# A two-part transformer kernel on eight cores: another split of the tokens, a folded tile, and a new order of steps

## The diff under test

The early core's tile 0 now begins 64 tokens ahead of the sequence (those 64 rows are masked), so it holds tokens -64 to 319 and delivers 320; the late core holds 128 to 511 and delivers the last 192. The late core needs the keys and values of the 32 tokens ahead of its first tile in layer 0: a fourth, quarter-size tile (the edge, 32 tokens, tile index 3) goes through the first attention, and its keys and values are made once, in steps `edge_*`. From layer index 2 on, only the second half of tile 0 has queries, scores and feed-forward; from layer index 3 on, only that half has keys and values. Such a half tile is folded: 64 tokens by 1,024 columns are put in one bank as 128 partitions by 512, so a step that ran in two pieces runs in one. `TURN` lists the steps of three units (a layer) in one turn, with its lag in layers and a tile for each; all orders are new. Late and early cores run the same program.

```diff
+def folded(m, j):
+    return m % OWN == 0 and m // OWN >= 2 + j
+def rows_of(m):
+    return slice(64, P) if folded(m, 0) else slice(0, P)
+def pieces(m, j):
+    return (2 * j,) if folded(m, j) else (2 * j, 2 * j + 1)
+def takes(kind, m, i):
+    if kind in ("qk", "rope", "rotate"):
+        return i in pieces(m, i // 2)
+    if kind in ("v", "move_v"):
+        return i == 0 or not folded(m, 1)
+    if kind in ("scores", "max", "shift", "exp", "sum", "over", "probs", "values"):
+        return i == 1 or not folded(m, 0)
+    if kind.startswith("edge"):
+        return m == 0
+    return True
...
 TURN = {
     "tensor": [
-        ("values", 3, 1), ("values", 3, 0), ("rope", 2, 1), ("rope", 2, 0), ("out_w", 3, 0), ("rope", 2, 3),
-        ("f_shift", 3, 0), ("rope", 2, 2), ("qk", 1, 2), ("scores", 2, 1), ("f_turn", 3, 0), ("gate", 3, 0),
-        ("value", 3, 0), ("scores", 2, 0), ("down", 3, 0), ("v", 1, 0), ("x_turn", 0, 0), ("v", 1, 1),
-        ("qk", 0, 0), ("probs", 2, 1), ("qk", 0, 3), ("probs", 2, 0), ("qk", 0, 1),
+        ("rope", 2, 2, 2), ("qk", 1, 0, 0), ("qk", 1, 0, 1), ("scores", 2, 2, 1), ("f_turn", 2, 1, 0), ("v", 1, 0, 1),
+        ("gate", 2, 1, 0), ("value", 2, 1, 0), ("scores", 2, 2, 0), ("down", 2, 1, 0), ("v", 2, 2, 0),
+        ("x_turn", 1, 1, 0), ("v", 1, 0, 0), ("qk", 1, 1, 3), ("qk", 1, 1, 2), ("probs", 2, 2, 1), ("qk", 1, 1, 1),
+        ("edge_kv", 0, 0, 0), ("probs", 2, 2, 0), ("qk", 1, 1, 0), ("values", 2, 2, 1), ("values", 2, 2, 0),
...
-    return [(kind, n - lag, i) for n in range(min(lags), UNITS + max(lags)) for kind, lag, i in turn
-            if 0 <= n - lag < UNITS]
+    steps = [(kind, OWN * (n - lag) + t, i) for n in range(min(lags), DEPTH + max(lags)) for kind, lag, t, i in turn
+             if 0 <= n - lag < DEPTH]
+    return [step for step in steps if takes(*step)]
...
+                elif kind == "edge_kv":
+                    tr.emptied(pe, "edge_turn", m, i)
+                    pe.wait_ge(sems["ld_w"][0], 16)
+                    tr.free(pe, kind, m, i)
+                    for k in range(2):
+                        for g in range(4):
+                            at = (1 + k) * INNER + g * HALF // 2
+                            last = nc.tensor.matmul(tr.bank(kind, m, i)[EDGE * g:EDGE * (g + 1),
+                                                                        k * HALF // 2:(k + 1) * HALF // 2],
+                                                    xT[:, 0, 0:EDGE], w[:, 0, at:at + HALF // 2],
+                                                    start=True, stop=True, skip_group_check=True)
+                    last.then_inc(tr.full, 1)
...
-                    nc.tensor.matmul(ring.bank(kind, m, i)[:], xT[:, l % 2, t * P:(t + 1) * P],
-                                     w[:, l % 2, c * HALF:(c + 1) * HALF], start=True, stop=True).then_inc(ring.full, 1)
+                    if folded(m, c // 2) or (kind == "v" and folded(m, 1)):
+                        both = w[:, l % 2, c * HALF:(c + 2) * HALF]
+                        for p in range(2):
+                            if kind == "v":
+                                dst, own = bank[64 * p:64 * p + 64], both[:, p * HALF:(p + 1) * HALF]
+                            else:
+                                dst = bank[64 * p:64 * p + 64].rearrange("p (k x) -> p k x", x=P)
+                                own = both.rearrange("p (k f x) -> p f k x", f=2, x=P)[:, p]
+                            last = nc.tensor.matmul(dst, xT[:, l % 2, at + 64:at + P], own, start=True, stop=True,
+                                                    skip_group_check=True)
+                        last.then_inc(ring.full, 1)
...
-                    for k, (f0, fn) in enumerate(FT):
-                        last = nc.tensor.matmul(tr.bank(kind, m, i)[0:fn, k * P:(k + 1) * P],
-                                                ffn[:, l % 2, first + f0:first + f0 + fn], xnT[:], start=True, stop=True)
+                    first, n = F_W1 + (FF if kind == "gate" else 0), P - rows_of(m).start
+                    for k, (f0, fn) in enumerate(FT):
+                        last = nc.tensor.matmul(tr.bank(kind, m, i)[0:fn, k * P:k * P + n],
+                                                ffn[:, l % 2, first + f0:first + f0 + fn], xnT[:, 0:n],
+                                                start=True, stop=True)
```

More of the change, by code:

```diff
@@ L73, in wait @@
     def wait(self, eng, m, i=0):
-        if m >= 0:
-            eng.wait_ge(self.sems[i], m + 1)
+        done = sum(self.counts(x, i) for x in range(m + 1))
+        if done:
+            eng.wait_ge(self.sems[i], done)
 class Ring:
@@ L87, in __init__, with last @@
                 self.place[key] = len(self.place)
+    def last(self, key):
+        while len(key) == 3 and key not in self.place and key[1] >= 0:
+            key = (key[0], key[1] - 1, key[2])
+        return self.place.get(key)
     def bank(self, *key):
@@ L100, in filled @@
     def filled(self, eng, *key):
-        if self.place.get(key) is not None:
-            eng.wait_ge(self.full, self.place[key] + 1)
+        at = self.last(key)
+        if at is not None:
+            eng.wait_ge(self.full, at + 1)
     def emptied(self, eng, *key):
-        eng.wait_ge(self.read(*key), self.place[key] // len(self.banks) + 1)
+        at = self.last(key)
+        if at is not None:
+            eng.wait_ge(self.reads[at % len(self.banks)], at // len(self.banks) + 1)
 def bcast(ap, n):
@@ L247, in _ @@
             rope_tables(nc, pool, big, sems, 0)
-            for t in range(OWN - 1):
-                pool.wait_ge(var2_ready, t + 1)
-                nc.gpsimd.tensor_tensor(rs2[:, t:t + 1], ve2[:, t:t + 1], half[:, t:t + 1], ALU.pow)
+            edge = consts[:, C_ROT_EDGE:].rearrange("p (i d) -> p i d", i=2)
+            nc.gpsimd.tensor_tensor(big["tab_edge"][:], edge,
+                                    big["rows"][:, 0, 2 * DH:4 * DH].rearrange("p (i d) -> p i d", i=2), ALU.mult)\
+                .then_inc(sems["tab_ready"], 1)
+            for n, t in enumerate(OUT_TILES[:-1]):
+                pool.wait_ge(var2_ready, n + 1)
+                own = slice(0, tokens(t))
+                nc.gpsimd.tensor_tensor(rs2[own, t:t + 1], ve2[own, t:t + 1], half[own, t:t + 1], ALU.pow)
         @block.scalar
@@ L395, in step @@
                     lr.filled(dve, kind, i)
[L396 to L400, removed]
+                    n = 8 if t < OWN else 4
+                    part = lr.bank(kind, i)[:, 0:n * NF].rearrange("p (h f) -> p h f", f=NF)
+                    nc.vector.tensor_reduce(m1[:, i, 0:n], part, AX.X, ALU.max).then_inc(q_max, 1)
+                    dve.wait_ge(q_max, Q_LOGITS.index(i) + 1)
+                    nc.vector.tensor_tensor(phi[:, i, 0:n * NF].rearrange("p (h f) -> p h f", f=NF), part,
+                                            bcast(m1[:, i, 0:n], NF), ALU.subtract).then_inc(lr.read(kind, i), 1)
                 elif kind == "head_max":
@@ L508, in step @@
                     lr.free(pe, kind, i)
-                    own = slice(64 * c, 64 * c + 64)
-                    nc.tensor.matmul(lr.bank(kind, i)[:], src[own, t * P:(t + 1) * P], att[own, A_RF:A_RF + HALF],
-                                     start=True, stop=True).then_inc(lr.full, 1)
+                    if kind == "q_logits" and t == OWN:
+                        for g in range(4):
+                            own, at = slice(64 * (g // 2), 64 * (g // 2) + 64), A_RF + (g % 2) * HALF // 2
+                            last = nc.tensor.matmul(lr.bank(kind, i)[EDGE * g:EDGE * (g + 1), 0:HALF // 2],
+                                                    src[own, t * P:t * P + EDGE], att[own, at:at + HALF // 2],
+                                                    start=True, stop=True, skip_group_check=True)
+                        last.then_inc(lr.full, 1)
+                    else:
+                        own = slice(64 * c, 64 * c + 64)
+                        nc.tensor.matmul(lr.bank(kind, i)[:], src[own, t * P:(t + 1) * P], att[own, A_RF:A_RF + HALF],
+                                         start=True, stop=True).then_inc(lr.full, 1)
                 elif kind == "q_turn":
-                    pe.wait_ge(phi_ready, i + 1)
+                    pe.wait_ge(phi_ready, Q_EXPS.index(i) + 1)
                     tr.free(pe, kind, i)
-                    for j in range(4):
+                    for j in range(4 if t < OWN else 2):
                         last = nc.tensor.transpose(tr.bank(kind, i)[:, j * P:(j + 1) * P],
@@ L581, in _, with table_of, moves @@
                 step(kind, i)
+def folded(m, j):
[14 more added lines that the diff above has]
+    return True
+def table_of(m, j):
+    l, t = divmod(m, OWN)
+    return (t - 1) % OWN if folded(l * OWN, j) else t
+def moves(m):
+    if folded(m, 1):
+        return 4
+    if folded(m, 0):
+        return 6
+    return 2 * (WPT + (m % OWN < OWN - 1))
 def load_qkv(sp, a, big, sems, l):
@@ new lines @@
```

(91 more changed lines are left out.)

405 lines of the change are left out of this document (275 added, 130 removed), and 3 rows, old and new, of the table TURN.

## What the kernel has to compute

```python
# x: (4, 512, 128); mod rows sa, ca, ga, sb, cb, gb come from c
h = layernorm(x) * (1 + ca) + sa
x = x + ga * random_feature_attention(h)        # 16 heads of 8, 64 features
h = layernorm(x) * (1 + cb) + sb
x = x + gb * stack(h)

def stack(x):
    for i in range(6):
        x = attn_layer(shift_tokens(x), Wqkv[i], q_scale[i], k_scale[i], Wo[i]) + x
        x = ffn_layer(shift_tokens(x), ln_g[i], ln_b[i], W1[i], b1[i], W2[i], b2[i]) + x
    return x

def attn_layer(x, Wqkv, qs, ksc, Wo):           # 16 heads of 64
    q, k, v = heads(x @ Wqkv)
    q, k = rotary(l2norm(q) * qs), rotary_inverse_scale(l2norm(k) * ksc)
    return local_attention(q, k, v) @ Wo        # windows of 32, each with the one before

def ffn_layer(x, g, bln, W1, b1, W2, b2):       # inner width 341
    a, gate = split((layernorm(x) * g + bln) @ W1 + b1)
    return a * gelu(gate) @ W2 + b2
```

## Baseline

| | before |
|---|---|
| median time | 420.31 us |
| profiled execution, its time | 420.04 us |
| its span, slowest core | 418.2 us |
| spans of the eight cores | 415.4 to 418.2 us |
| TensorE matmul busy | 366.0 us (88%) |
| TensorE weight load busy | 257.5 us (62%) |
| VectorE busy | 303.0 us (72%) |
| ScalarE busy | 311.4 us (74%) |
| GpSimd busy | 235.7 us (56%) |

### One profiled run, no edit

One profiled execution on the slowest core, in us unless ns is written; L12 is line 12 of the kernel. 1 busy time (PEld: TensorE's weight loads), 2 busy tenths in 40 slices (PEclk: granted clock), 3 DMA queues, 4 the chain that ended last, 5 costly groups with the idle time before them and its releaser, 6 DMA issues. The chain is left out here.

```text
span 418.2 us, 10809 instructions; the slowest of 8 cores (415.4 to 418.2 us)
## 1 busy us (share of the span) xinstructions
PE 366.0 (88%) x3912; PEld 257.5 (62%) x3912; DVE 303.0 (72%) x690; ACT 311.4 (74%) x579; POOL 235.7 (56%) x189
## 2 busy tenths in 40 slices
PE   3967659899999999999999999999999999988584
PEld 2335226667575767667676767667676767657463
DVE  2585696786878878786877878786877878782602
ACT  2574244979879897979879798978889797976532
POOL 7450166668465675648666657648468655645110
PEclk9989696999999999999999999999999999998967
DMA  6930030333053520444431636305363121303000
GB/s 136 337 141 0 2 92 9 87 139 89 8 153 137 178 75 21 101 153 106 128 82 49 206 78 148 88 2 131 133 155 112 40 61 44 102 2 97 7 2 6
DMA packets 16756, 38.03 MB, mean 91 GB/s; under 512 B 3264, under 2 KB 5056, under 8 KB 15936
## 3 DMA queue, kind: packets, MB, share of 16 engines
q1 hardware_dynamic: 16704, 37.34, 31.5%
HBM read 19.04 MB, written 0.20 MB: 46 GB/s over the span
## 5 line engine op out<-in xcount | busy, mean ns | idle before, releaser
L756 POOL TENSOR_TENSOR ts<-u 128x1024 f32<-128x1024 f32 x36 | 84.9, 2360 | 64.1 <-DVE u L926 63.7
L1025 PE MATMUL pH<-w,xT 128*128 128x512 f32 x144 | 76.8, 623 | 2.3 <-ACT xT L807 2.3
L761 POOL TENSOR_TENSOR ts<-ts,rs 128x1024 f32<-128x1024 f32 x36 | 67.7, 1902 | 10.9 <-DVE rs L916 10.9
L923 DVE TENSOR_TENSOR u<-pH,tab 128x512 f32<-128x512 f32 x72 | 49.5, 688 | 27.8 <-ACT sq L814 27.4
L767 POOL TENSOR_TENSOR pr<-pr,den 128x512 f32<-128x512 f32 x36 | 36.8, 1042 | 55.9 <-DVE den L951 55.9
L814 ACT ACTIVATE sq<-pH 128x512 f32<-128x512 f32 x72 | 42.4, 592 | 9.6 <-PE pH L1025 9.2
L926 DVE TENSOR_TENSOR u<-pH,tab 128x512 f32<-128x512 f32 x72 | 48.9, 680 | 0.0
L1034 PE MATMUL pT<-consts,ts 128*128 128x128 f32 x288 | 43.1, 285 | 4.8 <-POOL ts L761 4.8
L1071 PEld LDWEIGHTS pT<-pBD,vp 128*64 128x64 f32 x1152 | 37.9, 147 | 13.3 <-ACT pBD L863 13.3
L797 ACT ACT_TABLE_LOAD x35 | 44.9, 1283 | 0.6
L843 ACT ACTIVATE qBD<-pT 64x512 f32<-64x512 f32 x72 | 42.6, 591 | 3.4 <-PE pT L1034 2.4
(11 more groups left out here) (155 smaller groups left out, 612.2 us busy)
## 6 DMA issues: line engine op xcount, KB each, us to landing
vp<-vb SPq DMA_DIRECT2D x108, 128.0 KB, 2.4
w<-in_Wqkv SPq DMA_DIRECT2D x6, 1536.0 KB, 8.4
vp<-vb SPq DMA_DIRECT2D x60, 64.0 KB, 2.0
ffn<-in_ffn SPq DMA_DIRECT2D x6, 537.0 KB, 8.0
wo<-in_Wo SPq DMA_DIRECT2D x6, 512.0 KB, 6.4
rows<-in_rows SPq DMA_DIRECT2D x6, 192.0 KB, 5.8
consts<-in_consts SPq DMA_DIRECT2D x1, 384.0 KB, 9.5
att<-in_att SPq DMA_DIRECT2D x1, 320.0 KB, 6.4
```

What stands on the lines that cost most here:

```text
L756: nc.gpsimd.tensor_tensor(ts[:, i], u1[:, i], u2[:, i], ALU.add).then_inc(added[i], 1)
L761: nc.gpsimd.tensor_tensor(part, part, bcast(rs[:, i * H:(i + 1) * H], DH), ALU.mult)\
L923: nc.vector.tensor_tensor(u1[:, j, cols].rearrange("p (h d) -> p h d", d=DH), bank[:].rearrange("p (h d) -> p h d", d=DH), over_heads(tab[ ...
L1025: nc.tensor.matmul(ring.bank(kind, m, i)[:], xT[:, l % 2, t * P:(t + 1) * P], w[:, l % 2, c * HALF:(c + 1) * HALF], start=True, stop=True) ...
```

## Measured

The edit cost 1.3% of the run time.

The changed kernel takes 425.04 us (median; before, in the same comparison, 421.05 us): 1.013 times the time before, 95% interval 1.0102 to 1.0157. It is slower by a little more than 1%, where 407 us was forecast.

A forecast was written before the change was run, and what follows sets the result against it. The prediction took TensorE to bound the steady stretch: 420.3 us, less 19 us from folding tile 0, plus 6 us for the edge at the start, with the drain unchanged, gave 407 us, range 399 to 416.

The forecast's parts named there:

- TensorE bounds the layers: Steady stretch, 185 to 245 us: TensorE sets the pace, busy 57.32 of 60 us at full clock; ScalarE 51.62, VectorE 48.48.
- the edge costs 6 us at the start: Start: edge keys and values plus a quarter tile more through the first attention add 6 us, part hiding in gaps.
- the last tile's drain stays: End of the kernel: the drain keeps its length because the last tile is whole; no time saved or added.
- the one from 18 us of saved work to 19 us of saved time: Folded layers: 18 us less TensorE work over four layers counts as 19 us less time at the present 95% busy.
- 1.16 us a layer as saved for these scores: Folded layers, attention scores: dropping one half of tile 0's scores saves TensorE 1.16 us.
- The forecast's other side: Folded layers: skipped steps leave TensorE waiting on chains, 5% more idle, 18 us; about 425 us; no separate chance given.
- 4.1 to 4.6 us of TensorE a folded layer: Folded layers: rotary, scores, values, probability transposes and feed-forward save TensorE 4.6 us in three layers, 4.1 in one.
- The folded projections: Projections of folded tile 0: they still stream as many columns, so TensorE saves nothing there.
- The sixteen edge passes, put at 4.2 us: Start, edge keys and values: 16 passes of half width at 0.26 us each take 4.2 us on TensorE.

## Afterwards

### Why the prediction of 407 us was wrong

The forecast was: TensorE bounds the layers, folding tile 0 takes 18 us of its work away, which is 19 us of time at its 95% busy, the edge costs 6 us at the start, the last tile's drain stays; 420.3 - 19 + 6 = 407 us. Measured were 425.04 us against 421.05 us.

**The main cause: the work that the fold takes from TensorE came back as waiting, and the new order of steps makes whole layers longer.** The step that failed is the one from 18 us of saved work to 19 us of saved time: it took for granted that TensorE stays 95% busy in another order with half the steps of tile 0 gone. On core 0, whose clock is full in layers 1 to 4, TensorE is busy for 53.9 us and idle for 2.4 in a layer of the kernel before (56.3 us). In a folded layer of the changed kernel (54.7 us) it is busy for 49.8 us and idle for 5.0, which is 91% busy: 4.1 us less work gave 1.6 us less time.

Two runs show the parts. With whole tiles everywhere and the new order, the kernel took 440.66 us and a layer 59.1 us, at the same clock and with nearly the same matmuls: the new order alone costs 2.8 us a layer, 1.6 of them waiting. From there the fold takes 4.1 to 4.4 us off each of the layers 2 to 4. With the old order put back and the fold kept, the kernel took 428.53 us, and a folded layer 56.4 us, as long as a whole one: TensorE's busy time fell from 53.9 to 50.5 us a layer and its idle time rose from 2.4 to 5.9 us. So keeping the old order would not have saved the forecast.

One such wait can be placed. In both orders TensorE's list has half of tile 0's scores between the gate and the `down` step of tile 2, and a folded tile skips that half. With whole tiles TensorE waits 0.26 us there for the gate's product, with the fold 1.55 us, in either order; from the gate to `down` it is 3.1 us in all of them. The sum had counted 1.16 us a layer as saved for these scores.

**On the slowest core** of each kernel, which makes the time (core 3 after, core 2 before), layers 1 to 5 together took 281.6 us for 285.1: 3.4 us were gained where 19 were forecast. Layer 0 ended at 138.6 us for 130.3: 8.3 us were lost where 6 were forecast. On core 0, 5.9 us lost by the end of layer 0 and 0.8 in layer 1 were just repaid by 4.9 gained in layers 2 to 4 and 1.9 in layer 5.

**The forecast's other side** was 425 us, if skipped steps leave TensorE waiting on chains. Its mechanism is what came: idle time rose from 4% to 9% of a layer, near the 5% that it supposed. That its number came too is partly luck: it counted 18 us of waits in six layers of 60 us, and on core 0 they grew by 9.6 us over layers 1 to 4, of about 56 us each; the dearer start and the clock (below) made up the rest.

**TensorE bounds whole layers, not folded ones.** With much of the rotary, softmax and GpSimd work left out and no Gelu, a whole layer of the kernel before still took 55.9 us, 54.3 of them TensorE busy. With the same left out and the fold, TensorE still idles for 5.1 us a layer in the old order and 3.2 in the new one.

**The size of the saved work was near in sum, wrong in its parts.** Forecast were 4.1 to 4.6 us of TensorE a folded layer; measured were 53.9 - 49.8 = 4.1 us between the kernel before and the changed one, 3.4 us within the old order and 55.1 - 49.8 = 5.3 us within the new one. That the first agrees is partly luck. The folded projections were said to save nothing, since they stream as many columns, and they take half the time: in one folded layer the sixteen whole passes of the "pH" group (q and k) take 7.9 us and the eight folded ones 2.1 us.

```profile
L1300 PE MATMUL pH<-w,xT 128*128 128x512 f32 x16 | 7.9, 606 | 0.2 <-ACT xT L975 0.2
...
L1296 PE MATMUL pH<-w,xT 128*64 128x512 f32 x8 | 2.1, 606 | 0.0
```

That is 0.49 us for a pass of 128 columns of weights and 0.26 us for one of 64, though both stream 512 columns: the two halves of a folded bank run side by side. The Trainium skill, "TensorEngine Tiling (Array Packing)", section "Key Properties", says that different tiles of the array can load weights and multiply in parallel; the trace agrees, with passes that start in pairs 0.01 us apart and pairs 0.42 to 0.48 us apart.

**The start cost more than forecast on most cores, and for partly other reasons.** Layer 0 ended 5.9 us later on core 0 (137.0 for 131.1 us), against 6 us forecast, but 7.5 us later in the mean of the eight cores; with the old order put back it ended at 137.2 us in the mean, so most of this is not the new order. The sixteen edge passes, put at 4.2 us, were busy 1.9 us, as they start four at a time:

```profile
L1266 PE MATMUL pT<-w,xT 128*32 128x256 f32 x16 | 1.9, 634 | 0.5 <-ACT xT L981 0.5
```

On core 0 tile 0 enters the layers 4.0 us later (51.9 for 47.9 us), since the edge's steps on TensorE stand ahead of it from 49.2 to 51.9 us and the first attention is done 1.3 us later; the other 2.0 us are added within layer 0.

**The drain stayed only in part.** After the last step of the last tile 2.9 us follow in both kernels, and that tile ends 21.9 us after the one ahead of it, for 20.4 before. The whole last layer took 56.1 us for 58.0 us on core 0. The fold is not the reason: with whole tiles in the new order it took 56.2 us.

**The clock.** The forecast reckoned with one clock for all cores. Cores 0 and 1, with full clock in layers 1 to 4, ended at 417.5 us. On each of the other six the clock fell for a while to the lower of its two levels (1.2 of 2.4 GHz) in at least one of these layers, which then took 1.4 to 1.6 us more; they ended at 419.3 to 423.3 us, the slowest with two such layers. Core 2's layer 2, at a mean of 0.97, took 56.3 us with TensorE busy for 51.3, core 0's 54.7 us with 49.8. Before, no clock fell in layers 1 to 4, and the slowest core ended at 418.2 us. Why it fell is not settled. It fell there in the new order, with whole tiles too, and neither in the old order with the fold, where TensorE idles more (5.9 us a layer), nor in the new one when rotary, softmax, scaling and Gelu work were cut together. Ahead of core 2's fall TensorE was busy for 8.55 of 10.5 us (203 to 213.5 us), and on core 0, which kept its clock, for 8.52 in the same stretch.

**What holds a folded layer at 54.7 us** is settled only in part. It is not the sum of work of VectorE, ScalarE or GpSimd alone. With GpSimd's scaling cut to one head, 54.7 us stayed; without ScalarE's table changes, which took 5.2 us of its time a layer, it took 54.4 us; with rotary products, scaling, softmax sums and division for one head and no Gelu, 52.9 us, of which TensorE was busy 49.7. The 4.8 us of waits that the trace names in the changed kernel are mainly for the probabilities (1.9), the gate's product (1.6) and the normalised row (1.1), each just written by another engine. The first of these the new order makes with whole tiles too (2.3 us), the second comes with the fold. An order that fills them was not tried. About table changes the Trainium skill, "ScalarE: Activation LUTs", section "What ACT_TABLE_LOAD costs", gives about 1283 ns for a load and about 1380 ns more for a drain. The traces agree on the load (1283 ns) and show no such drain: in the changed kernel ScalarE's next instruction starts 0.02 us after the end of a load. Four loads a layer there, once gone, gave 0.3 us, and six a layer in the kernel before 0.2 us.

### What to carry to other kernels

A 95% busy engine tells that this order of this work keeps it fed; it does not tell that less work means as much less time. Where halved work sits beside whole work in fixed lists, ask of each step that goes which wait it used to fill: here half a tile's scores filled 1.3 us of a wait for the gate's product, and taking them out saved nothing there. A new order is a change of its own: time it on the old work first, as here 59.1 us against 56.3 us a layer showed at once.

### What was not expected of the hardware

Two f32 passes with 64 weight columns each, aimed at the two halves of a bank, cost together about what one pass of 128 columns costs (2 x 0.26 and 0.49 us), and sixteen passes with 32 weight columns and 256 streamed ones were busy 1.9 us in all. Cores that ran the same program had mean granted clocks between 0.942 and 0.958 and spans of 417.5 to 423.3 us; a layer in which the clock fell took 1.4 to 1.6 us more than the same layer on a core where it did not.
